# A two-layer Mamba/attention/mixture-of-experts block: the second expert stage accumulates in the output tensor itself

**Trace summary.** How to read it: one execution, slowest core, us unless ns; L and a number is a source line. 1 busy time by engine, 2 the same in 40 slices (tenths; PEclk the granted TensorE clock), 3 DMA queues, 4 the chain that set the end, 5 groups by cost and what they waited for, 6 DMA issues and landing times. The chain is left out here.

```text
span 2539.6 us, 34042 instructions
## 1 busy us (share of the span) xinstructions
PE 2335.5 (92%) x12534; PEld 1769.2 (70%) x12534; DVE 1399.0 (55%) x2483; ACT 1106.1 (44%) x1883; POOL 1120.3 (44%) x660
## 2 busy tenths in 40 slices
PE   6988999976999977999998989999999999949997
PEld 3368999963767755998896667777776777725554
DVE  4667888864222224555655865466456555453332
ACT  3466777711111113433533554646456454522211
POOL 0448999901232322442454445454545535203442
PEclk8899999987999998999999999999999999979999
DMA  3494362228221222000001100000000001054222
GB/s 113 193 372 151 105 270 84 92 96 267 65 35 30 35 38 80 1 1 1 1 1 36 40 1 19 24 1 19 1 23 1 20 9 34 1 190 134 43 43 64
DMA packets 109811, 173.53 MB, mean 68 GB/s; under 512 B 30770, under 2 KB 77874, under 8 KB 107572
## 3 DMA queue, kind: packets, MB, share of 16 engines
q1 hardware_dynamic: 94676, 150.59, 16.8%
q0 software_dynamic: 14976, 20.78, 4.8%
HBM read 122.24 MB, written 51.27 MB: 68 GB/s over the span
## 5 line engine op out<-in xcount | busy, mean ns | idle before, releaser
L668 POOL TENSOR_TENSOR mb_dbx<-mb_ud,mb_bb 128x1024 f32<-128x1024 f32 x128 | 301.8, 2363 | 81.0 <-DMA mb_dz<-mb_dbx 35.8
L528 DVE TENSOR_TENSOR_SCAN mb_h<-ps,mb_dbx 128x1024 f32<-128x1024 f32 x128 | 292.2, 2288 | 63.0 <-ACT ps L633 44.6
L2367 PE MATMUL ps<-a_eT,a_v 128*128 128x512 f32 x576 | 296.4, 596 | 4.8 <-ACT a_eT L2244 4.8
L2200 POOL TENSOR_TENSOR a_e<-a_e,a_rc 128x1024 f32<-128x1024 f32 (+5 forms) x144 | 189.1, 1320 | 247.9 <-DVE a_rc L2116 247.5
L1008 POOL DMA_INDIRECT e_acc<-e_hid,e_ids x78 | 123.7, 1586 | 371.0 <-DVE e_hid L1309 363.3
L2126 DVE TENSOR_REDUCE a_mx<-ps 128x1 f32<-128x1024 f32 (+7 forms) x256 | 192.6, 752 | 158.2 <-PE ps L2346 157.1
L2244 ACT ACTIVATE a_eT<-ps 128x512 f32<-128x512 f32 x288 | 171.2, 595 | 243.6 <-PE ps L2357 242.7
L809 PE MATMUL ps<-mb_dg,mb_hts 128*128 128x128 f32 x2048 | 251.1, 276 | 0.4
L809 PEld LDWEIGHTS ps<-mb_dg,mb_hts 128*128 128x128 f32 x2048 | 239.9, 193 | 1.9 <-issue 1.9
L1295 DVE COPY e_work<-ps 128x256 f32<-128x256 f32 x78 | 33.2, 425 | 357.3 <-PE ps L1126 357.3
L1872 POOL TENSOR_TENSOR a_elo<-a_e,a_ehi 128x1024 fp32r<-128x1024 f32 x48 | 117.8, 2453 | 221.3 <-ACT a_ehi L1725 115.8
(11 more groups left out here) (392 smaller groups left out, 5269.2 us busy)
## 6 DMA issues: line engine op xcount, KB each, us to landing
mb_bb<-mb_db_rows SPq DMA_DIRECT2D x16, 1024.0 KB, 12.9
mb_dg<-mb_ddiag SPq DMA_DIRECT2D x15, 1024.0 KB, 13.0
e_wg<-in_g SPq DMA_DIRECT2D x8, 688.0 KB, 9.9
e_wu<-in_u SPq DMA_DIRECT2D x8, 688.0 KB, 10.5
e_wd<-in_d SPq DMA_DIRECT2D x8, 640.0 KB, 10.5
mb_ddiag<-mb_dbx SPq DMA_DIRECT2D x8, 512.0 KB, 3.5
mb_xz<-mb_dxa SPq DMA_DIRECT2D x8, 512.0 KB, 3.5
mb_xz<-mb_dz SPq DMA_DIRECT2D x8, 512.0 KB, 4.4
```

Of the source, the lines that this page charges most:

```text
L528: dve.tensor_tensor_scan(h[:, at % 2, :], pair(at % 2), dbx[:, at % 2, :], 0.0, ALU.mult, ALU.add).then_inc(s_h, 1)
L668: pool.tensor_tensor(dbx[:, at % 2, :], ud[:, kk % 2, 0, :], bb[:, n, :], ALU.mult).then_inc(s_dbx, 1)
L2200: pool.tensor_tensor(probs(i, h), probs(i, h), rc[:, q:q + 1].to_broadcast([P, (i + 1) * P]), ALU.mult).then_inc(s["en"], 1)
L2367: mm = pe.matmul(ps[:, 6 + rows[u, i] % 2, :], v[:, j, u % 2, :], eT[:, k % ER, :], start=(j == 0), stop=(j == i))
```

**Old kernel.**

| what | us |
|---|---|
| median of 3 runs | 2543.26 (2538.41 to 2549.05) |
| the profiled execution, its own time | 2541.39 |
| span of its records | 2539.6 |
| TensorE busy | 2335.5 (92% of the span) |
| VectorE busy | 1399.0 (55%) |
| GpSimd busy | 1120.3 (44%) |

**Computes.**

```python
def moe(x, gate_w, w1, w3, w2):
    b, s, d = x.shape
    xt = x.reshape(b * s, d)
    logits = xt @ gate_w
    topv, topi = jax.lax.top_k(logits, TOPK)
    probs = jax.nn.softmax(topv, axis=-1)
    w = jnp.zeros_like(logits)
    for kk in range(TOPK):
        w = w + jax.nn.one_hot(topi[:, kk], E, dtype=logits.dtype) * probs[:, kk:kk + 1]
    out = jnp.zeros_like(xt)
    for e in range(E):
        h = jax.nn.silu(xt @ w1[e]) * (xt @ w3[e])
        out = out + w[:, e:e + 1] * (h @ w2[e])
    return out.reshape(b, s, d)
...
    h = hidden_states + attn_out
    out = h + moe(rmsnorm(h, norm2_w), gate_w, w1, w3, w2)
...
x = x + gb * _L1_ffn_ref(h, ...)
```

**Modification.** The residual of the second expert stage is stored to, and the tiles are added to, the output tensor `out_x`; that has 128 rows more for the padding slots, which the host drops. The tensor `e1_acc`, the copy at the end, the wait for it and its semaphore are gone. The first expert stage (`out` is None) keeps its DRAM tensor.

```diff
-        acc = nc.dram_tensor(f"e{layer}_acc", [ROWS + P, D], F32, kind="Internal").ap()
+        acc = out if out is not None else nc.dram_tensor(f"e{layer}_acc", [ROWS + P, D], F32, kind="Internal").ap()
...
             sp.wait_ge(s_add, 16 * S)
-            if out is not None:
-                sp.dma_start(out, acc[0:ROWS, :]).then_inc(s_end, 16)
-                sp.wait_ge(s_end, 16)
...
-    out = nc.dram_tensor("out_x", (B * L, D), F32, kind="ExternalOutput").ap()
+    out = nc.dram_tensor("out_x", (B * L + P, D), F32, kind="ExternalOutput").ap()
     program(nc, d, out)
     r = _run(nc, [{f"in_{k}": v for k, v in host.items()}], core_ids=[0])
-    return r.results[0]["out_x"].reshape(B, L, D)
+    return r.results[0]["out_x"][:B * L].reshape(B, L, D)
```

More of the change, by code:

```diff
@@ L859 @@
             "bt", "exd", "ex", "m", "rank", "oht", "v0", "ohs", "id", "ids", "texp", "xtp", "xts", "ws", "gu",
-            "sg", "h", "thp", "hts", "y", "ys", "end",
+            "sg", "h", "thp", "hts", "y", "ys",
             *(f"w{e}" for e in range(EXP)))
@@ L940, in moe @@
         s_xtp, s_xts, s_ws, s_gu, s_sg, s_h = sem("xtp"), sem("xts"), sem("ws"), sem("gu"), sem("sg"), sem("h")
-        s_thp, s_hts, s_y, s_ys, s_end = sem("thp"), sem("hts"), sem("y"), sem("ys"), sem("end")
+        s_thp, s_hts, s_y, s_ys = sem("thp"), sem("hts"), sem("y"), sem("ys")
         block = ctx.enter_context(nc.Block())
```

**Predicted.** The prediction took TensorE to set the pace in the second expert stage, with the whole copy on the path at its end. Removing it gave 2543.3 - 8.7 = 2534.6 us, range 2529 to 2541.

**After the run.** Change in run time: -0.21%.

| | before | after |
|---|---|---|
| median, us (22 runs each) | 2543.15 | 2537.93 |
| lowest to highest | 2538.41 to 2549.05 | 2534.48 to 2545.32 |
| ratio, 95% interval | | 0.9979 (0.9973 to 0.9985) |
| the profiled execution, its own time | 2541.39 | 2538.22 |
| its span | 2539.6 | 2536.4 |

The kernel became 0.21% faster: 5.2 us by the medians, 3.8 to 6.9 us by the interval. 8.7 us had been forecast. One execution of the kernel with the whole copy put back, which is measured further down, was slow at 5687.14 us against 2539.08 to 2547.89 for its other ten, and the ratios compare fast runs alone.

The account below looks back on a forecast made before the run.

Parts of the forecast that it names:

- TensorE sets the pace, so where the sum lives does not matter until the last tile: Second expert stage: additions start 6.16 us apart and land in 3.8, leaving about 2.4 us of slack per period.
- The store of the residual costs nothing more: Early in the second expert stage, off the chain: the store moves the same 2048 KB and still takes about 11.5 us.
- At the end nothing overlaps, so the whole copy lies on the path, 8.5 us and perhaps 0.2 more: End of the second expert stage: removing the serial copy saves its 8.5 us, perhaps 0.2 us more with its wait.
- The closing of the program stays: After the sync queue's last wait: the span ends 0.4 us later, and this closing remains after the change.

**Why the prediction was right in direction and half wrong in size.**

The measured 2537.93 us lie in the range of 2529 to 2541 and within half a per cent of before, as forecast as likeliest, and 3.3 us above the 2534.6 that were named. That the time lay in the range speaks little for the sum: the range allowed a gain of 2 to 14 us, so a step that was wrong by half could hide in it.

- **"TensorE sets the pace, so where the sum lives does not matter until the last tile": right in what it gave, a little too general.** Of the 39 additions 37 waited for VectorE's result; two, the last among them, waited for the landing of the one before, 7.7 us together before and 7.8 after. The additions land a median 3.8 us after their issue before and after, and with the copy put back on top of the changed kernel the time is that of the kernel before (0.9998, interval 0.9989 to 1.0008).
- **"The store of the residual costs nothing more": right.** It landed in 11.5 us before and 11.6 after.
- **"At the end nothing overlaps, so the whole copy lies on the path, 8.5 us and perhaps 0.2 more": this step failed.** At the end of the stage GpSimd runs a closing instruction, a drain, that takes 8.2 us from the issue of the last addition, and this ran beside the copy. The end was the later of two: the landing of the copy, 12.4 us behind the start of the last addition, and GpSimd's drain, 8.0 us behind it. Taking the copy away brings the end from the first to the second. The tail, from the start of the last addition to the end of the span, was 12.8 us before and 8.2 after: it lost 4.6 us, not 8.7, and inside the 3.8 to 6.9 us that the runs measured.
- **"The closing of the program stays", taken as the 0.4 us seen behind the copy: failed with it.** Behind the sync queue's last wait there were 0.4 us before and 4.4 after.

The kernel became faster because the copy left the end, by 4.6 us of the tail, and the tail lost no more than that, about half of the forecast, because GpSimd's drain of 8.2 us then set the end. That was shown from two sides. A copy of 128 rows put at the end of the changed kernel, which took 2.4 us to land, left the tail at 8.2 us. Making GpSimd wait for the last landing before it drained, with all else as in the changed kernel, lengthened the tail to 10.5 us, and the drain took 6.4 us even so.

The profile of before held the answer. The first expert stage is built by the same function and has no copy at its end. The waits of the sync queue there (before, 930 to 960 us; L871 is where all five engines meet at the end of the stage) were:

```profile
SPq L871 <- DMA e_acc<-e_hid,e_ids: 307.9, 1, 307.9
...
SPq L871 <- PEq L871: 4.2, 1, 4.2
```

The additions had landed, and the stage still took 4.2 us to close. That is what the second stage had to come to without its copy, and 8.7 - 4.2 = 4.5 us would have been the forecast.

What stays open: the medians differ by 5.2 us and the tail by 4.6. The 0.6 us between lie inside the interval and were not followed. What GpSimd does in its drain is open too.

**What to carry to other kernels.**

When the last thing in a chain is removed, the end moves to whatever else was running beside it, so list what every engine does until the barrier, the closing instructions too; the gain is the distance to the second latest, here 4.6 us where 8.7 had been forecast. If the same code runs elsewhere in the kernel without the piece in question, read its end there first. In this kernel, count about 8 us from the issue of the last GpSimd indirect DMA to the end of the stage; until then short work on another queue is free, as the 128-row copy with its 2.4 us was.

**What the runs showed of the hardware.**

GpSimd's drain behind indirect DMAs was unexpected. In the profiles of all five kernels it took 8.20 to 8.23 us where it stood directly behind the issue of the last one, in the second expert stage as in the first, and 6.43 us where GpSimd had first waited for the landing. At the ends of the three stages in which GpSimd had run only elementwise work, the drain was done within 0.1 us of the last operation (kernel before): in the first of them, the scan of the first layer, it lasted 2.46 us around an operation of 2.36 us. It took 0.05 us between the layers, where GpSimd had only cleared semaphores. That the indirect DMAs are what makes it long is read from this comparison of stages; no run took them away.

The record of an indirect DMA spans neither its landing nor this: it is 1.55 us long, the landing comes a median 3.8 us after the issue, and the drain ends 8.0 us behind the record's start. On the first of these, the Trainium skill, Perfetto Trace Analysis, section "DMA Instruction — SWDGE (GPSIMD)", says that the profiler's end of such an instruction is when the last of the DSPs has written its descriptors, not when the data has moved; this trace agrees that the record does not last until the landing, with 1.55 against 3.8 us, and no run here shows the descriptors.
